# A graph network: the top 16 sought on logits, GpSimd ordered behind the keep pass, and the residual input added a layer earlier

## What was changed

The top 16 are sought on the logits, not on their exponentials, so the row maximum is the first of the sixteen and the pass for it goes; the exponentials are written to another tile, and the keep pass masks them there. The split of the next group's rows (`h_low`) comes behind the search. GpSimd waits for the keep pass in each step of the last stage. The input is added, and its statistics are taken and rooted, in the steps of the last layer. One copy of the ELU is folded into a shift vector. In layer 0 the statistics are taken at the end of a step and rooted after the second norm's root.

```diff
@@ last stage, VectorE
             def top_eight(d):
-                wait_alone(dve, exp_done, UNITS + d + 1)
+                wait_alone(dve, leaky_done, d + 1)
                 for c in range(TILES):
                     ins = nc.vector.max(top8[:, c, :], prob[:, c, :])
                 ins.then_inc(top8_done, 1)
                 wait_alone(dve, top8_done, d + 1)
+                nc.vector.tensor_scalar(neg_max[:, :], top8[:, :, 0], -1.0, None, ALU.mult
+                                        ).then_inc(max_done, 1)
...
+            def keep(d):
                 dve.wait_ge(next8_done, d + 1)
+                dve.wait_ge(exp_done, UNITS + d + 1)
...
-                    ins = nc.vector.scalar_tensor_tensor(prob[:, c, :], prob[:, c, :],
-                                                         next8[:, c, kth:kth + 1], prob[:, c, :],
+                    ins = nc.vector.scalar_tensor_tensor(weight[:, c, :], prob[:, c, :],
+                                                         next8[:, c, kth:kth + 1], weight[:, c, :],
                                                          ALU.is_ge, ALU.mult)
...
             def final_step(k, p):
-                row_max(u)
+                final_logits(k)
+                top_eight(k)
+                keep_top(k)
                 if more:
                     h_low(u + 1)
-                if not (isinstance(k, int) and k + 2 >= GROUPS):
-                    final_moments(k + 2)
-                top_eight(k)
-                keep_top(k)
+                keep(k)
+                if isinstance(k, int) and k == 0:
+                    final_moments(GROUPS - 1)
@@ last stage, GpSimd
             def final_step(k, p):
-                if not (isinstance(k, int) and k + 3 >= GROUPS):
-                    add_input(k + 3, 1 - p, (k + 3) // 2)
-                if not (isinstance(k, int) and k + 2 >= GROUPS):
-                    relu_root(GROUPS + k + 2)
-                    final_mask(k + 2, p, (k + 2) // 2)
+                wait_alone(pool, kept_done, k + 1)
                 if not (isinstance(k, int) and k == 0):
                     add_result(k - 1)
+                if not (isinstance(k, int) and k + 2 >= GROUPS):
+                    final_mask(k + 2, p, (k + 2) // 2)
@@ last layer, GpSimd
+            def last_step(d, follows=True, relu_norm=None):
+                t = t0 + d
+                gather_scale(last, t + 1)
+                if follows:
+                    attend(t + 2)
+                gather_bias(last, t + 1, follows)
+                feed_scale(last, t, relu_norm)
+                add_input(d)
@@ all layers, GpSimd
-            def feed_scale(l, t):
+            def feed_scale(l, t, relu_norm=None):
                 root(norm2_index(t))
+                if relu_norm is not None:
+                    relu_root(relu_norm)
                 wait_alone(pool, norm2_done, t + 1)
...
-                if relu_norm is not None:
-                    relu_root(relu_norm)
-                feed_scale(l, t)
+                feed_scale(l, t, relu_norm)
@@ all layers, VectorE, end of a step
-                if enters:
-                    enter(t + AHEAD)
-                if final is not None:
-                    final_moments(final)
...
                 residual2(t, 1)
                 norm2_moments(t)
+                if enters:
+                    enter(t + AHEAD)
+                if final is not None:
+                    final_moments(final)
@@ last stage, ScalarE
-                nc.scalar.activation(elu_neg, elu_neg, ACT.Exp, scale=-1.0).then_inc(elu_exp, 1)
-                act.wait_ge(elu_exp, d + 1)
-                nc.scalar.activation(elu_neg, elu_neg, ACT.Copy, bias=-1.0).then_inc(elu_done, 1)
+                nc.scalar.activation(elu_neg, elu_neg, ACT.Exp, scale=-1.0).then_inc(elu_done, 1)
```

More of the change, by code:

```diff
@@ L112, in gnn_adjacency_kernel @@
         relu_var_eps = sb("relu_var_eps", [P, TILES], F32)
-        relu_rstd = sb("relu_rstd", [P, TILES], F32)
+        relu_rstd = sb("relu_rstd", [P, GROUPS, TILES], F32)
         neg_mean = sb("neg_mean", [P, TILES], F32)
-        relu_shift = sb("relu_shift", [P, TILES], F32)
+        relu_shift = sb("relu_shift", [P, GROUPS, TILES], F32)
         top_lists = sb("top_lists", [P, 2, TILES, 8], F32)
@@ L138, in gnn_adjacency_kernel @@
         wo_hi, wo_lo = x_hi[:, 0:KB, :], x_lo[:, 0:KB, :]
-        wo_raw = w_raw[:, 1, 0:KB * D].rearrange("p (k d) -> p k d", k=KB)
+        wo_raw = vec[:, 0, 2:2 + KB, :]
+        weight = w_raw[:, 0, :].rearrange("p (c n) -> p c n", n=N)
         wa, wa_hi, wa_lo = src_dst[:, 0, :], dst_hi, dst_lo
@@ L204, in gnn_adjacency_kernel @@
         gamma2_done = sem("gamma2_done")
-        xin_loaded = [sem(f"xin_loaded{i}") for i in range(2)]
+        xin_loaded = sem("xin_loaded")
         adj2_loaded = [sem(f"adj2_loaded{i}") for i in range(2)]
@@ L221, in gnn_adjacency_kernel @@
         neg_part = sem("neg_part")
-        elu_exp = sem("elu_exp")
         elu_done = sem("elu_done")
@@ L375, in _, with load_x @@
             load_weights(LAYERS - 1, 3)
+            def load_x(d):
+                if not (isinstance(d, int) and d == 0):
+                    wait_alone(sp, xin_loaded, DMA * d)
+                if not (isinstance(d, int) and d < 2):
+                    wait_alone(sp, x1_done, d - 1)
+                sp.dma_start(w_raw[:, bass.ds(d % 2, 1), :].rearrange("p s (c d) -> p (s c) d",
+                                                                      c=TILES),
+                             dram_group(x_rows, d)).then_inc(xin_loaded, DMA)
             sp.wait_ge(w_split, CHUNKS * LAYERS)
-            sp.dma_start(w_raw[:, 0, :].rearrange("p (c d) -> p c d", c=TILES),
-                         dram_group(x_rows, 0)).then_inc(xin_loaded[0], DMA)
+            load_x(0)
+            load_x(1)
+            sp.wait_ge(x_ready, GROUPS)
             sp.dma_start(wo_raw, w_out.rearrange("(k p) d -> p k d", p=P)).then_inc(wo_loaded, DMA)
-            sp.wait_ge(x_ready, GROUPS)
             sp.dma_start(vec[:, 0, 0:2, :].rearrange("p v d -> p (v d)"),
@@ L385, in _ @@
                 load_mask((LAYERS - 1) * GROUPS + g + 3)
-            def load_x(d, slot):
-                sp.dma_start(w_raw[:, slot, :].rearrange("p (c d) -> p c d", c=TILES),
-                             dram_group(x_rows, d)).then_inc(xin_loaded[slot], DMA)
+                load_x(g + 2)
+            load_x(GROUPS - 1)
             def load_adj(d, slot):
@@ L402, in final_io @@
             def final_io(j, p):
-                if not (isinstance(j, int) and j + 4 >= GROUPS):
-                    wait_alone(sp, x1_done, j + 3)
-                    load_x(j + 4, p)
                 if not (isinstance(j, int) and j + 3 >= GROUPS):
@@ L411, in final_io @@
                     store_out(j - 1, 1 - p)
-            sp.wait_ge(wa_split, 1)
-            load_x(1, 1)
             for slot in range(2):
@@ L417, in _ @@
                 load_adj(slot, slot)
-            for d in (2, 3):
-                sp.wait_ge(x1_done, d - 1)
-                load_x(d, d % 2)
             sp.wait_ge(mask3_done, 1)
@@ L450, in relu_root @@
                 wait_alone(pool, relu_eps_done, n + 1)
-                if not (isinstance(n, int) and n == 0):
-                    wait_alone(pool, relu_done, n)
-                nc.gpsimd.tensor_tensor(relu_rstd[:, :], relu_var_eps[:, :], minus_half[:, :],
+                root_row, shift_row = (part[:, bass.ds(n % GROUPS, 1), :].rearrange(
+                    "p g c -> p (g c)") for part in (relu_rstd, relu_shift))
+                nc.gpsimd.tensor_tensor(root_row, relu_var_eps[:, :], minus_half[:, :],
                                         ALU.pow).then_inc(relu_rstd_done, 1)
                 wait_alone(pool, relu_rstd_done, n + 1)
-                nc.gpsimd.tensor_tensor(relu_shift[:, :], neg_mean[:, :], relu_rstd[:, :],
+                nc.gpsimd.tensor_tensor(shift_row, neg_mean[:, :], root_row,
                                         ALU.mult).then_inc(relu_shift_done, 1)
@@ L528, in _ @@
             fold_row_bias(1, LAYERS)
-            pool.wait_ge(row_bias_set, 2)
+            last_shift = vec[:, LAYERS - 1, VEC.index("beta2"), :]
+            nc.gpsimd.tensor_scalar(last_shift, last_shift, -1.0, None, ALU.add
+                                    ).then_inc(row_bias_set, 1)
+            pool.wait_ge(row_bias_set, 3)
             with pool.Fori(0, GROUPS - AHEAD) as t:
@@ L540, in _, with add_input @@
             last, t0 = LAYERS - 1, (LAYERS - 1) * GROUPS
[L541 to L546, removed]
+            def add_input(d):
+                wait_alone(pool, xin_loaded, DMA * (d + 1))
+                wait_alone(pool, x_ready, t0 + d + 1)
                 nc.gpsimd.tensor_tensor(unit_state(d), unit_state(d),
-                                        w_raw[:, slot, :].rearrange("p (c d) -> p c d", c=TILES),
+                                        w_raw[:, bass.ds(d % 2, 1), :].rearrange(
```

(72 more changed lines are left out.)

## The computation

```python
def layer(x, l):                     # 3 layers, 32 graphs of 256 nodes, 256 features
    s = leaky(x @ w_src + (x @ w_dst).T + b)          # slope 0.2
    h = layernorm(x + softmax(where(mask, s, -inf)) @ x, g1, beta1)
    return layernorm(h + gelu(h @ W1 + b1) @ W2 + b2, g2, beta2)
h = relu(norm(x));  x = x + layer(layer(layer(h, 0), 1), 2)
h = relu(norm(x));  Wh = h @ W
e = where(adj > 0, leaky(Wh @ a1 + (Wh @ a2).T), -9e15)
p = softmax(e);     p = where(p < 16th_largest(p), 0, p)   # per row
out = x + elu(p @ Wh)
```

## The kernel as it stood

| what | before |
| --- | --- |
| median of 3 runs (lowest, highest) | 1756.27 us (1749.65, 1762.03) |
| profiled execution, its span | 1754.51 us, 1751.5 us |
| TensorE, VectorE busy | 1602.7 us (92%), 1439.6 us (82%) |
| ScalarE, GpSimd busy | 1245.6 us (71%), 890.9 us (51%) |
| mean granted TensorE clock | 0.964 |
| the keep pass from 1500 us on (L1365) | 62.3 us in 48 parts, mean 1359 ns |
| last stage, 1460 to 1700 us: granted clock | 0.86 to 0.92 in slices of 40 us |

### One profiled run, no edit

The page is one execution under the profiler, slowest core; times in us unless marked ns, Lnnn a source line. Parts: engine busy times, 40 slices in busy tenths (PEclk is TensorE's granted clock), DMA queues, the critical chain, the costliest instruction groups (busy, mean ns, idle before and its releaser), DMA issues.

```text
span 1751.5 us, 35414 instructions
## 1 busy us (share of the span) xinstructions
PE 1602.7 (92%) x10752; PEld 1482.7 (85%) x10752; DVE 1439.6 (82%) x4027; ACT 1245.6 (71%) x2457; POOL 890.9 (51%) x727
## 2 busy tenths in 40 slices
PE   3799999999999999999999999999999987878782
PEld 3688888888998999999999999999999877777772
DVE  6789898989878887888878787888878669989994
ACT  3687878787777777777777777777777646666673
POOL 2264646464635444454544545454444665665542
PEclk9899999999999999999999999999999998898896
DMA  5211010101010000000001100000000022223101
GB/s 189 89 35 58 32 59 31 60 30 42 7 37 7 12 6 12 12 6 12 6 12 43 48 6 12 12 6 12 6 12 0 25 97 73 72 74 105 60 25 36
DMA packets 54504, 64.75 MB, mean 37 GB/s; under 512 B 2624, under 2 KB 47168, under 8 KB 54336
## 3 DMA queue, kind: packets, MB, share of 16 engines
q1 hardware_dynamic: 54464, 64.25, 11.4%
HBM read 51.66 MB, written 12.58 MB: 37 GB/s over the span
## 4 chain that ended last, share of the span: by engine, by line
PE 59%; DVE 23%; issue 8%; POOL 4%; ACT 2%; DVEq 1%; POOLq 0%; DMA 0%; SPq 0%; ACTq 0%
PE y_ps L796 8%; PE y_ps L798 8%; PE y_ps L797 8%; PE z_ps L796 8%; PE z_ps L797 7%; PE z_ps L798 7%; DVE prob L1365 4%; DVE g_raw L1078 2%; PE s_ps L796 2%; PE s_ps L798 2%; PE s_ps L797 2%; DVE relu_stats L1039 2%; PE z_ps L840 2%; PE s_ps L819 2%; POOL h_bias L487 2%
## 5 line engine op out<-in xcount | busy, mean ns | idle before, releaser
L796 PE MATMUL y_ps<-w_hi,gt_hi 128*128 128x256 f32 x1536 | 440.8, 287 | 0.0
L797 PE MATMUL y_ps<-w_lo,gt_hi 128*128 128x256 f32 x1536 | 435.8, 284 | 0.0
L798 PE MATMUL y_ps<-w_hi,gt_lo 128*128 128x256 f32 x1536 | 435.7, 284 | 0.0
L652 ACT ACTIVATE z_ps<-z_ps,b_col 128x512 f32<-128x512 f32 x384 | 254.8, 663 | 152.9 <-PE z_ps L798 139.7
L796 PE MATMUL z_ps<-ht_hi,w_hi 128*128 128x512 f32 x768 | 306.3, 399 | 27.6 <-DVE ht_lo L1177 26.7
L487 POOL TENSOR_TENSOR h_bias<-h,vec 128x1024 f32 (+1 forms) x48 | 115.3, 2403 | 414.2 <-DVE neg_max L1132 411.9
L1183 DVE TENSOR_TENSOR gt_lo<-z_ps,gt_hi 128x512 fp32r<-128x512 f32 x384 | 263.4, 686 | 70.6 <-ACT gt_hi L655 69.7
L797 PE MATMUL z_ps<-ht_lo,w_hi 128*128 128x512 f32 x768 | 300.6, 391 | 0.0
L798 PE MATMUL z_ps<-ht_hi,w_lo 128*128 128x512 f32 x768 | 299.8, 390 | 0.0
L797 PEld LDWEIGHTS y_ps<-w_lo,gt_hi 128*128 128x128 f32 x1536 | 295.9, 193 | 1.9
L796 PEld LDWEIGHTS y_ps<-w_hi,gt_hi 128*128 128x128 f32 x1536 | 295.6, 192 | 2.1
(11 more groups left out here) (121 smaller groups left out, 3902.0 us busy)
## 6 DMA issues: line engine op xcount, KB each, us to landing
h_bias<-in_adj SPq DMA_DIRECT2D x19, 512.0 KB, 5.2
state<-in_x SPq DMA_DIRECT2D x16, 512.0 KB, 3.6
mask<-mask_store SPq DMA_DIRECT2D x32, 256.0 KB, 2.6
w_raw<-in_x SPq DMA_DIRECT2D x16, 512.0 KB, 4.5
out_x<-state SPq DMA_DIRECT2D x16, 512.0 KB, 3.3
w_raw<-in_adj SPq DMA_DIRECT2D x13, 512.0 KB, 4.4
w_raw<-in_w SPq DMA_DIRECT2D x12, 512.0 KB, 4.7
mask_store<-mask SPq DMA_DIRECT2D x16, 256.0 KB, 4.2
```

The costliest lines, as they stand in the source:

```text
L652: nc.scalar.activation(z_ps[:, f % RING, :], z_ps[:, f % RING, :], ACT.Gelu, bias=b1_col[:, bass.ds(l * FB + f, 1)]).then_inc(g_done, 1)
L796: nc.tensor.matmul(out_ap, l_hi, r_hi, start=(first and n == 0), stop=False)
L797: nc.tensor.matmul(out_ap, l_hi, r_lo, start=False, stop=False)
L798: ins = nc.tensor.matmul(out_ap, l_lo, r_hi, start=False, stop=(last and n == len(pairs) - 1))
```

## A guess before measuring

VectorE was taken to set the last stage's pace, with the change turning most of its saving into waiting for TensorE. Gains of 5 + 8 + 12 less 9 gave 16 us off, 1740 us, range 1716 to 1757 us.

## On the chip

New time over old: 1.0071, so slower.

The changed kernel takes 1766.51 us (median of 12 runs, 1764.25 to 1770.06) against 1754.54 us for the kernel before (median of 12, 1748.32 to 1762.03): ratio 1.0071, 95% interval 1.0059 to 1.0083. It is slower by 0.7%. The profiled execution after has a span of 1762.3 us; before it was 1751.5 us.

A forecast was written before the change was run, and what follows sets the result against it.

The forecast's parts named there:

- a slower outcome: Whole kernel: about 1768 us if the last layer's units each grow by 2.5 us or more and the serial loop exceeds 19.6 us.
- The serial loop: Last stage: late split makes TensorE and VectorE wait in turn, about 19.2 us a step; 14 periods give back about 5 us.
- the projection: Last stage, TensorE: first term of the loop after the split, taken as 2.97 us.
- the loop's other terms: Last stage: scores 2.94 and about 2.25 us, transposes 1.0, copies and edges 2.3, logits 1.25, search 5.05, split 1.3.
- the gate frees the keep pass: Last stage: gating GpSimd behind VectorE's 5.87 us keep pass helps cut VectorE's share of a group by about 7 us.
- The end of the kernel: Last group: no row maximum, a short keep pass and one copy fewer are worth about 8 us.
- Layer 0: Layer 0: statistics and their root put behind what the norm waits for, about 1 us for each of 13 units, 12 us.
- The last layer: Last layer: GpSimd's addition delays the next transposes' scale, VectorE gets 1.8 us of statistics; costs about 0.7 us a unit, 9 us.
- the slack: Last layer: delay of the scale that the next transposes await can be absorbed up to about 1.6 us; the addition exceeds it.

## Looking back

### Why the prediction was wrong

The prediction said 1740 us, 16 us off, in a range of 1716 to 1757 us, and the kernel came out at 1766.5 us, 0.7% slower. The main cause is an ordering in the last stage: the changed kernel splits the next group's transposed rows into high and low parts only after the search for the top 16. With nothing but that split put back ahead of the search, the changed kernel took 1691.8 us instead of 1766.5, 3.5% faster than the kernel before, and a step of the last stage 15.52 us instead of 20.43. With nothing but that split moved behind the search, the old kernel rose from 1752.2 us in that comparison to 1821.6, and its step from 19.61 to 23.95 us. So the change took 90.8 us of busy time off VectorE in 14 steps of the last stage and lost all of it, and 11 us more, to a chain in which VectorE and TensorE wait for each other in turn. The gains elsewhere were then eaten by a last layer that grew by 21.8 us. The prediction did name a slower outcome, about 1768 us, but tied it to a last layer with units longer by 2.5 us as well; they grew by 1.62 us.

**The serial loop was seen and priced too low.** The prediction summed it from the split through the projection, the scores, the transposes, the copies, the logits and the search to the next split: 19.2 us (its terms add up to 19.1), against a step of about 19.6 us before, so 5 us of gain. It measured 20.43 us; over all 15 steps, from the first to the last logits, the stage grew by 13.0 us. The term that failed is the projection, taken as 2.97 us from the trace before. There TensorE had idled only 0.96 us ahead of it. In the loop TensorE has idled 3.5 to 4 us, and the first seventeen or so of its 24 matmuls start 0.21 us apart instead of 0.12: in one window of 4.6 us around a projection the granted clock is 0.63, between the lower level, 1.2 GHz, and the higher, 2.4 GHz. The projection shown took 4.47 us, 1.5 us more, which is the miss and a little over; the loop's other terms, followed through the same step, came within about 0.4 us each of what they were taken as. With the split ahead of the search TensorE's waits are at most 1.9 us, and the granted clock over the steps is 0.99. The Trainium skill's page "TensorE: Matmul & The Clock Gate" (What's actually happening) states that the array's default is the lower clock and that activity releases it; by that rule an idle gap in a loop is paid for twice, and the trace agrees (4.47 us behind a gap of 3.47 us, 2.97 us behind one of 0.96 us).

**That the gate frees the keep pass was wrong.** The pass did fall as foreseen, from 5.87 to 1.66 us, but without the gate the kernel took 1764.9 us and the four parts of the pass kept their 0.48 us. GpSimd's additions there wait for ScalarE's exponential, which ends after the keep pass; what keeps the two apart is probably the new order of the search and the exponential or the work moved out of GpSimd's step. Which of these it is, was not tried. Nor could the shorter pass move the step: once the split closed the loop, the pass was off the chain, and VectorE idled 5.51 us waiting for transposes.

**The end of the kernel was right.** Row maximum, short keep pass and the copy that went were put at 8 us; the stretch from the last logits to the end fell by 8.7 us.

**Layer 0 was right in size, probably by luck.** Forecast were 12 us; a unit fell from 29.09 to 27.96 us, and the kernel was 13.7 us ahead by the end of that layer. The prediction laid it to the norm, whose root stood behind the root of the entering statistics on GpSimd. But in the trace before the norm waited for its root only 0.2 us a unit, while TensorE waited 13.7 us over 11 units for the low part of the layer's own transposed rows, which VectorE reached only after the entering statistics. After the change that wait is gone, which points to the place of VectorE's statistics and not to the roots. The two moves were not tried apart, so this is not shown.

**The last layer was right in sign and far too small.** Forecast were 9 us, by an addition that delays the scale for the next transposes, with statistics on VectorE besides. A unit grew from 27.51 to 29.13 us, and the layer and the way to the first logits cost 21.8 us. ScalarE did wait 2.4 us a unit longer for the scale, but TensorE's weight loads for those transposes waited only 0.2 us a unit: the slack, taken as 1.6 us, was larger. The step that failed is the choice of what waits; two other waits, one of them behind the statistics, were the larger part. TensorE waited 0.6 us a unit in the second product of the feed-forward part (the contraction), because one of VectorE's node products, a node's features times a score vector, which reads two tiles in SBUF, stood still while GpSimd's addition ran (1.87 us instead of 0.41). And it waited 0.3 us a unit for the low part that the aggregation needs, behind the moved statistics of 1.8 us. Counted from the starts of TensorE's matmuls, against the same kernel with both pieces of work cut down, the three places lose 0.17, 0.91 and 0.56 us, which make up the 1.62 us of a unit. With the addition cut to 8 of 256 columns the unit took 28.05 us and the kernel 17.9 us less; with the statistics of one tile in four 28.79 us and 5.1 us less; with both 27.51 us and 21.8 us less. VectorE had the idle time for this work in sum, but not at the places where it was put. The Trainium skill's page "SBUF — State Buffer" (SBUF: two separate sides) describes one pair of ports that VectorE and GpSimd lock for a whole instruction, the other being blocked meanwhile. The trace agrees: in one of these runs a product that began 0.31 us after an addition of 2.41 us took 2.39 us and ended 0.29 us after it.

### What to carry to other kernels

When an engine's work in a pipelined step is cut, first write down what the other engine needs from it to start the next step, and do that part first: the same VectorE work gave a step of 20.43 us with the split behind the search and 15.52 us with it ahead. Price a loop between two engines with the durations it will have after its own idle gaps, not with those of a trace without gaps. Before work is moved into a stage with slack, look at what runs on the other engines in those very microseconds, and whether anything behind it is awaited: 2.4 us of GpSimd's and 1.8 us of VectorE's cost 1.62 us a unit in a layer where VectorE had idle time.

### What the runs showed of the hardware that was not expected

A node product of VectorE that overlapped GpSimd did not run at half speed: it waited until GpSimd's operation was over and ended some 0.3 us behind it, taking 2.39 us beside an addition of 2.41 us and 1.25 us beside a copy of 1.18 us, against 0.41 us alone. The other way round is seen too: a product that began 0.06 us after an addition took 0.39 us, and the addition 2.72 us. And TensorE's projection of 24 matmuls took 2.97 us after an idle gap of 0.96 us and 4.47 us after one of 3.47 us.
